# GpSimd multiplies the chain's state by the decays, VectorE adds the keys' products in two masked sums

**Profile.** One profiled execution on the slowest core, in us unless ns is written; L12 is line 12 of the kernel. 1 busy time (PEld: TensorE's weight loads), 2 busy tenths in 40 slices (PEclk: granted clock), 3 DMA queues, 4 the chain that ended last, 5 costly groups with the idle time before them and its releaser, 6 DMA issues. The chain is left out here.

```text
span 4178.3 us, 115070 instructions
## 1 busy us (share of the span) xinstructions
PE 3503.2 (84%) x41174; PEld 1847.7 (44%) x41175; DVE 2487.0 (60%) x5336; ACT 2103.3 (50%) x4024; POOL 1188.5 (28%) x2400
## 2 busy tenths in 40 slices
PE   8699999999999999860788867544779699888999
PEld 5222222323222232250555644433667566544677
DVE  7788888888888888763112248458255432235433
ACT  2488888888888888640333423312500122254322
POOL 1222222222222222025336863704523133110000
PEclk9799999999999999985999988556855699899999
DMA  1000000000000000643465533446722200333353
GB/s 54 7 7 6 6 6 6 7 6 6 7 6 6 7 6 6 252 122 111 159 224 177 163 109 125 130 134 204 233 66 75 76 10 1 106 126 134 113 182 125
DMA packets 274342, 345.03 MB, mean 83 GB/s; under 512 B 36768, under 2 KB 185248, under 8 KB 274208
## 3 DMA queue, kind: packets, MB, share of 16 engines
q1 hardware_dynamic: 237840, 288.88, 21.3%
q0 software_dynamic: 15888, 46.16, 3.5%
q10 hardware_dynamic: 20480, 8.40, 0.7%
HBM read 198.11 MB, written 135.79 MB: 80 GB/s over the span
## 5 line engine op out<-in xcount | busy, mean ns | idle before, releaser
L946 DVE TENSOR_REDUCE att_maxes<-att_ps_m 128x1 f32<-128x512 f32 x2048 | 1307.8, 685 | 232.1 <-PE att_ps_m L790 230.0
L901 ACT ACTIVATE att_prob<-att_ps_s 128x512 f32<-128x512 f32 x2048 | 1105.5, 599 | 223.1 <-PE att_ps_s L800 210.5
L800 PE MATMUL att_ps_s<-att_q_t,att_k_t 99*128 99x512 bf16 x2048 | 687.6, 386 | 8.7 <-ACT att_prob L901 7.9
L811 PE MATMUL att_ps_o<-att_prob,att_v_h 128*32 128x512 f32 x4096 | 546.3, 605 | 0.7 <-ACT att_prob L901 0.7
L788 PE MATMUL att_ps_m<-att_k_t,att_q_t 48*128 48x512 bf16 x1024 | 399.0, 390 | 16.2 <-DVE att_maxes L946 11.4
L790 PE MATMUL att_ps_m<-z_sb 48*128 48x512 bf16 x1024 | 399.5, 390 | 0.0
L788 PEld LDWEIGHTS att_ps_m<-att_k_t,att_q_t 48*128 48x128 bf16 x1024 | 94.6, 92 | 610.2 <-DVE att_maxes L946 508.4
L699 POOL CAST att_max_parts<-att_neg_max 128x4 bf16<-128x4 f32 x128 | 24.9, 194 | 1154.5 <-DVE att_neg_max L953 1154.5
L1575 DVE TENSOR_TENSOR experts_h<-experts_gs,experts_ps_g 128x128 f32<-128x128 f32 x192 | 55.2, 288 | 425.4 <-ACT experts_gs L1556 404.9
L800 PEld LDWEIGHTS att_ps_s<-att_q_t,att_k_t 99*128 99x128 bf16 x2048 | 157.7, 96 | 281.3 <-ACT att_prob L901 134.5
L1528 PE MATMUL experts_ps_g<-w_gu,experts_x_t 128*128 x768 | 220.0, 410 | 34.5 <-issue 17.4
(11 more groups left out here) (361 smaller groups left out, 6408.9 us busy)
## 6 DMA issues: line engine op xcount, KB each, us to landing
xf_t<-logits_t SPq DMA_DIRECT2D x16, 2048.0 KB, 8.5
slots_x<-zeros SPq DMA_DIRECT2D x97, 256.0 KB, 3.2
experts_xs<-slots_x SPq DMA_DIRECT2D x48, 512.0 KB
slots_y<-experts_y SPq DMA_DIRECT2D x48, 512.0 KB
logits_t<-sstat_logit SPq DMA_DIRECT2D x64, 256.0 KB
proj<-comb_pr SPq DMA_DIRECT2D x8, 1600.0 KB
mix_pr<-proj SPq DMA_DIRECT2D x32, 400.0 KB
gram_qk_in<-proj SPq DMA_DIRECT2D x32, 256.0 KB
```

The lines of the kernel that those rows point to most:

```text
L800: pe.matmul(ps_s[bank(p, i)][:, :], k_t[0:ROWS, p, tile * P:(tile + 1) * P], q_t[0:ROWS, p, chunk * W:(chunk + 1) * W], start=True, stop=T ...
L811: mm = pe.matmul(ps_o[i * VW:(i + 1) * VW, :], v_h[:, p, group * GK + i, :], prob[:, (j * GK + i) % (RING * GK), :], start=(group == 0), s ...
L901: nc.scalar.activation(prob[:, i % (RING * GK), :], ps_s[bank(p, i)][:, :], ACT.Exp, scale=SCALE).then_inc(expd.sem, 1)
L946: v.tensor_reduce(maxes[:, p, tile, c:c + 1], ps_m[bank(p, i)][:, :], X, ALU.max).then_inc(reduced.sem, 1)
```

**Old kernel.**

| what | value |
| --- | --- |
| time, median of 3 runs | 4174.26 us (4172.37 to 4174.94) |
| the profiled execution's own time; its span | 4180.13 us; 4178.3 us |
| chain, first product with ps_w to last write of the state | 3028.6 to 3267.8 us |
| 3070 to 3110 us, inside the chain: TensorE busy, weight loads, VectorE, GpSimd, ScalarE | 36.34, 31.18, 23.20, 14.56, 0.00 us of 40 |
| granted TensorE clock in that stretch | 0.50 |
| GpSimd's product that makes a diagonal block, 128 x 128, 128 of them | 401 ns each |
| ScalarE's queue: one load of u_in, 8 per tile | 364 ns each (median) |

**Reference program.**

```python
def step(Sst, inp):
    q_t, k_t, v_t, b_t, g_t = inp
    Sst = Sst * g_t[..., None, None]
    kS = jnp.einsum('bhk,bhkv->bhv', k_t, Sst)
    Sst = Sst + b_t[..., None, None] * jnp.einsum('bhk,bhv->bhkv', k_t, v_t - kS)
    o_t = jnp.einsum('bhk,bhkv->bhv', q_t, Sst)
    return (Sst, o_t)
_, out = jax.lax.scan(step, S0, (qt, kt, vt, bt, gt))
```

**Patch.** The diagonal blocks, TensorE's products with them and the mask held as a tile go. GpSimd multiplies the state by the decays into a new tile, faded, as soon as both halves of the state are written. The keys' products now start their sums in ps_u. VectorE's one masked product per sequence and step becomes two scalar_tensor_tensor operations, one for each half of the columns: ps_u times a column of the mask, plus faded. The copy of the matrices moves from GpSimd to ScalarE, behind its loads.

```diff
             def load(t, p):
                 for b in range(B):
...
-            staged(act, N, load)
+
+            def fetch(t, p):
+                for b in range(B):
+                    act.wait_ge(k_us[b].sem, k_us[b].before(t))
+                    hold(act, gate)
+                for s in range(SETS):
+                    b, half = divmod(s, KD)
+                    nc.scalar.copy(w[:, p, s, :, :].rearrange("q n x -> q (n x)"),
+                                   w_q[half][:, bass.ds(t * CB + b * NCB, CB), :, :].rearrange("q n a t -> q (n a t)")).then_inc(fetched.sem, 1)
...
+            def fade(t, p):
+                for c in range(CB):
+                    for b in range(B):
+                        sets = slice(KD * b, KD * b + KD)
+                        pool.wait_ge(states[b].sem, states[b].at(t, 2 * c))
+                        hold(pool, gate)
+                        pool.tensor_tensor(faded[:, c % 2, sets, :, :].rearrange("q s e d -> q s (e d)"),
+                                           state[:, c % 2, sets, :, :].rearrange("q s e d -> q s (e d)"),
+                                           gam_col[:, :, bass.ds(t * CB + b * NCB + c, 1)].to_broadcast([P, KD, 32]),
+                                           ALU.mult).then_inc(fades[b].sem, 1)
...
                         mm.then_inc(w_s[b].sem, 1)
-                        for s in range(KD * b, KD * b + KD):
-                            for j in range(4):
-                                own = slice(32 * j, 32 * j + 32)
-                                mm = pe.matmul(ps_u[own, s, 0:32], fade[own, p, s, c, :], state[own, c % 2, s, :, :].rearrange("q e d -> q (e d)"),
-                                               start=True, stop=False, skip_group_check=True)
-                        mm.then_inc(faded[b].sem, 1)
                     for b in range(B):
                         pe.wait_ge(us[b].sem, us[b].at(t, c + 1))
-                        pe.wait_ge(faded[b].sem, faded[b].at(t, c + 1))
                         hold(pe, gate)
...
                                 mm = pe.matmul(ps_u[32 * j:32 * j + 32, s, 0:32], k_in[own, p, c, cols], u[own, p, c, cols],
-                                               start=False, stop=True, skip_group_check=True)
+                                               start=True, stop=True, skip_group_check=True)
...
                         v.wait_ge(k_us[b].sem, k_us[b].at(t, c + 1))
-                        v.tensor_tensor(state[:, 1 - c % 2, sets, :, :].rearrange("q s e d -> q s (e d)"), ps_u[:, sets, 0:32],
-                                        own_half[:, :, :].rearrange("q e d -> q (e d)").unsqueeze(1).to_broadcast([P, KD, 32]),
-                                        ALU.mult).then_inc(states[b].sem, 1)
+                        v.wait_ge(fades[b].sem, fades[b].at(t, c + 1))
+                        hold(v, gate)
+                        for e in range(2):
+                            v.scalar_tensor_tensor(state[:, 1 - c % 2, sets, e, :], ps_u[:, sets, HD * e:HD * (e + 1)], halves[:, e:e + 1],
+                                                   faded[:, c % 2, sets, e, :], ALU.mult, ALU.add).then_inc(states[b].sem, 1)
```

More of the change, by code:

```diff
@@ L2394, in phase_chain @@
         w = ph.sb("w", [P, 2, SETS, CB, 2 * CL])
-        fade = ph.sb("fade", [P, 2, SETS, CB, 32])
-        eye = ph.sb("eye", [P, 32])
-        own_half = ph.sb("own_half", [P, 2, HD])
+        faded = ph.sb("faded", [P, 2, SETS, 2, HD])
         u_in = ph.sb("u_in", [P, 2, CB, P])
@@ L2408, in phase_chain @@
         k_landed = ph.transfers("k_landed", SETS)
-        fetched = ph.steps("fetched", 2 * SETS)
+        fetched = ph.steps("fetched", SETS)
         w_s = [ph.steps(f"w_s{b}", CB) for b in range(B)]
@@ L2412, in phase_chain @@
         k_us = [ph.steps(f"k_us{b}", CB) for b in range(B)]
-        faded = [ph.steps(f"faded{b}", CB) for b in range(B)]
-        states = [ph.steps(f"states{b}", CB) for b in range(B)]
+        fades = [ph.steps(f"fades{b}", CB) for b in range(B)]
+        states = [ph.steps(f"states{b}", 2 * CB) for b in range(B)]
         stored = ph.transfers("stored", SETS)
@@ L2424, in _ @@
                 s.prime(sp)
-            sp.wait_ge(cleared, 7)
+            sp.wait_ge(cleared, 2)
             def load(t, p):
@@ L2449, in _ @@
         def _(act):
-            u_landed.prime(act)
+            for s in (u_landed, fetched):
+                s.prime(act)
             def load(t, p):
@@ L2464, in _, with load_and_fetch @@
+            def load_and_fetch(t, p):
+                load(t, p)
+                fetch(t, p)
+            staged(act, N, load_and_fetch)
         @block.gpsimd
         def _(pool):
-            fetched.prime(pool)
+            for s in fades:
+                s.prime(pool)
             pool.memset(k_in[:, :, :, :], 0.0).then_inc(cleared, 1)
             pool.memset(state[:, :, :, :, :], 0.0).then_inc(cleared, 1)
[L2469 to L2480, removed]
@@ L2481, in _ @@
-            staged(pool, N, fetch)
+            pool.wait_ge(cleared, 2)
+            def fade(t, p):
[8 more added lines that the diff above has]
+                                           ALU.mult).then_inc(fades[b].sem, 1)
@@ L2483, in _ @@
+            staged(pool, N, fade)
         @block.tensor
         def _(pe):
-            for s in w_s + k_us + faded:
+            for s in w_s + k_us:
                 s.prime(pe)
-            pe.wait_ge(cleared, 7)
+            pe.wait_ge(cleared, 2)
             def chunks(t, p):
@@ L2493, in chunks @@
                     for b in range(B):
-                        pe.wait_ge(states[b].sem, states[b].at(t, c))
+                        pe.wait_ge(states[b].sem, states[b].at(t, 2 * c))
                         hold(pe, gate)
@@ L2524, in _ @@
                 s.prime(v)
[L2525 to L2529, removed]
+            v.wait_ge(cleared, 2)
             def chunks(t, p):
```

**Outcome.** Run time went up by 0.83%.

The kernel takes 4207.77 us (median of 4 runs, 4205.75 to 4209.16) against 4174.6 us before (median, now of 4 runs), 33.2 us more. The ratio of the runs, which is not exactly the quotient of the two medians, is 1.0083, with a 95% interval of 1.0069 to 1.0096: slower by 0.8%, clear of the noise. The profiled execution has a span of 4206.9 us (before 4178.3 us). The difference lies in the chain: from its first product to its last write of the state it takes 239.2 us before and 268.6 us after, 29.4 us more, while the profiled spans differ by 28.6 us.

A forecast was written before the change was run, and what follows sets the result against it. The prediction took the latency of a ring of dependent instructions to bound the chain. Per step, 0.27 us (sums) plus 0.03 (wait) less 0.03 (TensorE's lighter queue) gave 0.27 us x 128 = 34.6 us, so 4209 us, range 4194 to 4222.

The forecast's parts named there:

- a ring of dependent instructions: In the chain, the latency of dependent instructions, not an engine's work, was to bound the kernel: 1.70 us per step, no gap.
- the rival: TensorE's issue paces the chain's steps; removed loads, up to 0.45 us per step, outweigh 0.27 us: about 4151 us; faster: 0.05.
- the 0.49 us that it names as from state to u: In a chain step, 0.49 us from state to u, with no products with diagonal blocks ahead of it.
- The 0.03 us that TensorE's lighter queue was to give back per step: On TensorE in the chain, removing the products with diagonal blocks was to save 0.03 us per step.
- GpSimd's product and ScalarE's copies stay hidden: GpSimd's product has over 1 us (401 ns for 128 x 128 elements); ScalarE's copies follow 2.9 us of loads with room left.
- The term for the two sums: On VectorE's state, two sums were to take 490 ns instead of 225, estimated as 0.27 us more per step.
- The term for the added wait: On VectorE, the added wait was to cost a further 0.03 us per step.
- The sum: Over the chain, 0.27 us per step x 128 steps = 34.6 us more, giving 4209 us; slower had chance 0.91.

**Why the prediction was right, and where its terms were not.**

The kernel went from 4174.6 to 4207.77 us. The main cause is two additions on VectorE to a ring of dependent instructions: products of the state with the matrices, u, the keys' products, the next state, and again. A step of the chain went from 1.71 to 2.03 us: 0.14 us because the wait for GpSimd's product, with its semaphore step, stands between TensorE's signal and the state, and 0.18 us because the state is two instructions that take 0.41 us together instead of one of 0.225 us. With that wait moved ahead of the wait for TensorE, a step took 1.89 us; with one sum over all columns (the masking of half of them left out), 1.91 us; with both, and the semaphore raised by one per sum, 1.77 us and the kernel 4182.93 us.

- That the chain is bound by a ring of dependent instructions, not by an engine's work, held. With TensorE's products with diagonal blocks alone taken out of the kernel before, a step kept its 1.71 us and the kernel took 4176.35 us against 4174.84 us measured beside it. So the rival, that these products' loads pace the steps at up to 0.45 us each, falls. One reading in the argument was off: the 0.49 us that it names as from state to u run from the products with ps_w to u; from the state it is 0.83 us.
- The 0.03 us that TensorE's lighter queue was to give back per step, for which the prediction had no row, was too much: in that run a pass of eight steps fell by 0.03 us, 0.004 us per step.
- That GpSimd's product and ScalarE's copies stay hidden held in the steps. Once, at the start, the first product did wait for ScalarE's copies: it came 8.2 us into the phase and not 5.4 us, but before had waited there for the loads of u, and the first u came 0.75 us earlier. GpSimd's product took 294 ns, and ended 0.63 us before it was read; with the wait moved and one sum, a step was only 0.06 us above before although GpSimd still worked in each. Those 0.06 us are the longer instruction: 283 ns against 224 ns.
- The term for the two sums was mis-sized. Each took 244 ns (median), as the slope of longer sums gave (245 ns), but the prediction added them in full to 490 ns. The second starts before the first has ended, so the pair takes 0.41 us and costs 0.18 us more per step, not 0.27 us.
- The term for the added wait was mis-sized the other way: 0.03 us foreseen, with no row for it, and 0.14 us measured. The Trainium skill (VectorE: DVE Perf Modes, "Rules for kernel authors") advises to minimize the number of operations, not of semaphores, in chained operations. Here a semaphore step of its own on the ring cost 0.14 us, more than the 0.12 us that one sum in place of two gave back, and the measurement decides.
- The sum came out right, 4209 us foreseen and 4207.77 us measured, but in part by luck. Per step the errors cancel only in part: 0.27 us foreseen, 0.32 us in the traces, which would make 41 us over 128 steps and not the 34.6 us foreseen. What brought it down to the measured 33.2 us the prediction did not have: 0.17 us less growth at each seam between passes of the loop (eight steps each), a first pass 3.1 us shorter, and a first u that came 0.75 us earlier. The first pass was shorter because TensorE's pauses in it fell from 9.0 to 3.6 us; with the products with diagonal blocks alone taken out of the kernel before they fell to 6.4 us. What these pauses are stays open.

**What to carry to other kernels.**

Find the ring first, by reading the starts of one step in a timeline: work removed from a busy engine beside it gives nothing, and each instruction added on it counts in every step. When a step gains a second producer, wait for the one that is done early first, so that its semaphore step runs before the late signal comes, and let the instruction itself carry the wait for the late one. The trace tells whether it does: here the separate semaphore instruction came back when the sum raised its semaphore by 2. Price two instructions in a row by a row that shows two in a row, not by twice the duration of one.

**What the runs showed of the hardware that was not expected.**

A semaphore step of 50 ns on VectorE's queue (21 ns where it ran early) delayed the sum behind it by 0.14 us when it stood behind the late signal, and not at all when it stood ahead of it. With one sum that raised its semaphore by 2, behind the moved wait, a semaphore instruction of 21 ns appeared for the wait right above the sum and the state began 0.07 us later; raised by 1, it was gone. Two independent sums on VectorE of 244 ns each took 0.41 us.
